# Moving the step sizes of blocks 2 and 3 into the scan loop of a state-space layer

**Profiler page.** How to read it: one execution, slowest core, us unless ns; L and a number is a source line. 1 busy time by engine, 2 the same in 40 slices (tenths; PEclk the granted TensorE clock), 3 DMA queues, 4 the chain that set the end, 5 groups by cost and what they waited for, 6 DMA issues and landing times. The chain is left out here.

```text
span 761.7 us, 10522 instructions
## 1 busy us (share of the span) xinstructions
PE 642.0 (84%) x3166; PEld 406.9 (53%) x3166; DVE 592.8 (78%) x1040; ACT 440.9 (58%) x792; POOL 476.7 (63%) x393
## 2 busy tenths in 40 slices
PE   8779776997699964488887999999999978899991
PEld 5333212352133410045535898999998954588860
DVE  6687889699998999999887776778797876344328
ACT  3566898686987887757772445545445331344420
POOL 4069699788998999999862423332435446265550
PEclk9889987999779997588999999999999999999997
DMA  7092344425144443944224844533433042444318
GB/s 189 23 213 61 76 94 111 111 48 136 38 111 110 111 111 89 246 102 95 49 86 113 254 140 149 177 126 109 154 119 116 20 119 94 133 154 163 114 36 298
DMA packets 61621, 91.35 MB, mean 120 GB/s; under 512 B 13589, under 2 KB 46552, under 8 KB 61566
## 3 DMA queue, kind: packets, MB, share of 16 engines
q1 hardware_dynamic: 52190, 76.19, 37.9%
q0 software_dynamic: 3936, 8.72, 3.1%
q10 hardware_dynamic: 5440, 5.77, 2.3%
HBM read 36.54 MB, written 22.62 MB: 78 GB/s over the span
## 5 line engine op out<-in xcount | busy, mean ns | idle before, releaser
L608 DVE TENSOR_TENSOR_SCAN h<-ps,hlast,b_in 128x512 f32<-128x512 f32 x256 | 306.7, 1260 | 11.7 <-ACT ps L499 10.8
L305 POOL TENSOR_TENSOR b_in<-rep,b_rep 128x1024 f32<-128x1024 f32 x126 | 294.6, 2365 | 32.2 <-DVE h L608 32.0
L499 ACT ACTIVATE ps<-rep,neg_a 128x512 f32<-128x512 f32 x256 | 170.8, 684 | 39.5 <-DVE h L608 38.6
L816 PE MATMUL ps<-h,pick 128*32 128x512 f32 x512 | 78.6, 691 | 41.0 <-DVE h L608 40.6
L649 PE MATMUL ps<-xnT,w_in 128*128 128x512 f32 x128 | 67.6, 678 | 13.8 <-ACT xnT L359 8.6
L1120 POOL DMA_INDIRECT rows_by_token<-yt,yrow x46 | 44.8, 975 | 41.9 <-issue 27.1
L1259 DVE TENSOR_TENSOR p_lo<-ps,p_hi 128x512 fp32r<-128x512 f32 x64 | 35.1, 592 | 36.0 <-ACT p_hi L1131 35.0
L1527 PE MATMUL ps<-v_hi,p_hi 128*128 128x256 f32 x208 | 59.9, 288 | 1.2 <-DVE x_res L1382 1.2
L816 PEld LDWEIGHTS ps<-h,pick 128*32 128x32 f32 x512 | 10.7, 114 | 90.8 <-DVE h L608 75.0
L1527 PE MATMUL ps<-v_lo,p_hi 128*128 128x256 f32 x208 | 58.4, 281 | 0.0
L1527 PE MATMUL ps<-v_hi,p_lo 128*128 128x256 f32 x208 | 58.2, 280 | 0.0
(11 more groups left out here) (269 smaller groups left out, 1373.9 us busy)
## 6 DMA issues: line engine op xcount, KB each, us to landing
rep<-dt_u SPq DMA_DIRECT2D x248, 128.0 KB, 2.4
mask_sb<-in_mask_BxSxS_ik_dram SPq DMA_DIRECT2D x16, 800.5 KB, 4.6
xt<-rows_by_block SPq DMA_DIRECT2D x23, 258.0 KB
rows_by_block<-pad SPq DMA_DIRECT2D x4, 1032.0 KB, 9.2
rows_by_token<-pad ACTq DMA_DIRECT2D x4, 1024.0 KB, 6.2
yb<-rows_by_token SPq DMA_DIRECT2D x4, 512.0 KB, 5.6
w_exp<-L_ffn_expert_gate_w_dram SPq DMA_DIRECT2D x15, 128.0 KB
w_exp<-n_L_ffn_expert_up_w_dram SPq DMA_DIRECT2D x15, 128.0 KB
```

The lines of the kernel that those rows point to most:

```text
L305: pool.tensor_tensor(b_in[:, (t - 1) % NB:(t - 1) % NB + 2, :], u_rep[:, n % 2, j - 1:j + 1, :], b_rep[q % 2][:, g, :].unsqueeze(1).to_bro ...
L499: act.activation(psA[:, t % NDA, :], dt_rep[:, n % 2, j, :], ACT.Exp, scale=neg_a[:, k:k + 1]).then_inc(exp_ready, 1)
L608: dve.tensor_tensor_scan(h[:, QC * (s % NH) + j, :], psA[:, t % NDA, :], b_in[:, t % NB, :], hlast[:, k:k + 1], ALU.mult, ALU.add).then_in ...
L816: last = pe.matmul(psY[32 * j:32 * j + 32, :], pick[:, :], h[:, QC * (s % NH) + j, :], start=False, stop=(g == NG - 1))
```

**Timings so far.**

| what | before |
|---|---|
| time, median of 3 runs | 764.85 us (763.4 to 765.8) |
| the profiled execution's own time, and its span | 763.4 us, 761.7 us |
| VectorE busy, share of the span | 592.8 us, 78% |
| 256 scans (VectorE), mean of one | 1260 ns |
| `step_bias`, its two operations (VectorE) | 0.74 and 0.69 us |
| `step_and_input`, its two operations (VectorE) | 0.68 and 0.69 us |
| a logarithm step, its two operations (ScalarE) | 0.61 and 0.63 us |
| an evacuation of B (`evac_b`, ScalarE) | 0.60 us |
| the DMA queues from 38 to 47 us | 212 GB/s, 0.88 busy |
| VectorE busy from 290 to 350 us | 59.35 us |

**Computes.**

```python
xz = x @ W_in                                  # x: layernorm, (1, 2048, 256)
x_proj, z = jnp.split(xz, 2, axis=-1)          # 512 channels each
x_conv = silu(causal_conv4(x_proj) + conv_b)
dt_in, B_ssm = jnp.split(x_conv @ W_x, 2, axis=-1)   # 16 and 16
dt = softplus(dt_in @ W_dt + b_dt)             # (1, 2048, 512)
A = -exp(A_log)                                # (512, 16)
# for every position, channel and state:
h = h * exp(dt * A) + dt * B * x_conv
y = h.sum(states)
out = ((y + x_conv * D) * silu(z)) @ W_out
```

**Change tried.**

- The first tiles of B are all evacuated ahead of the loop (`evac_b`), where before three of them stood in its first steps.
- `step_bias` for blocks 2 and 3 stands behind scans 1 and 2, the logarithm steps behind the exponentials of tiles 5 and 6, and `step_and_input` behind scans 6 and 7; before, all of them stood ahead of the first tile.
- SyncE's queue issues all four copies of group 1; before, ScalarE's queue issued two of them.
- `normalize(1)` stands ahead of the negations that make `neg_a`.

```diff
+LATE_ABS, LATE_EXP, LATE_STEP = (1, 2), (5, 6), (6, 7)
@@ SyncE
                 for j in range(QC):
-                    if n == 0 and j < 2:
+                    if n == 0 and j == 0:
                         spread(sp_, n, j, range(0, 2))
                     elif n or j != POOL_J:
                         spread(sp_, n, j)
@@ ScalarE
             act.wait_ge(u_ready, 1)
             spread(act, 0, 0, range(2, QC))
-            spread(act, 0, 1, range(2, QC))
-            evac_b(0, 0)
-            log_step(2)
-            log_step(3)
+            for g in range(NG):
+                evac_b(0, g)
             act.wait_ge(ident_ok, 2)
             act.activation(minus[:, :], ident[:, :], ACT.Copy, scale=-1.0).then_inc(minus_ready, 1)
             act.wait_ge(consts_ready, 1)
+            act.wait_ge(br_ready, NG)
             for t in range(TILES * NQ):
...
-                if 1 <= t < NG:
-                    evac_b(0, t)
-                if t < NG:
-                    act.wait_ge(br_ready, t + 1)
                 if t == KM:
                     act.wait_ge(v_evac, KM)
...
+                if t in LATE_EXP:
+                    log_step(2 + LATE_EXP.index(t))
                 for c, f in front_slots(t):
@@ VectorE
             moments(1)
+            normalize(1)
             dve.wait_ge(a_exp, 1)
             for r in range(QC):
...
             last.then_inc(consts_ready, 1)
-            normalize(1)
@@ VectorE, ahead of the loop
             step_and_input(0)
             step_and_input(1)
-            step_bias(2)
-            step_bias(3)
-            step_and_input(2)
-            step_and_input(3)
             for t in range(TILES * NQ):
...
                 dve.tensor_tensor_scan(h[:, QC * (s % NH) + j, :], psA[:, t % NDA, :], b_in[:, t % NB, :],
                                        hlast[:, k:k + 1], ALU.mult, ALU.add).then_inc(scanned, 1)
+                if t in LATE_ABS:
+                    step_bias(2 + LATE_ABS.index(t))
+                if t in LATE_STEP:
+                    step_and_input(2 + LATE_STEP.index(t))
```

**Forecast.** The first scan's wait for its replicated row, GpSimd's product and the step sizes, then TensorE's pace, were taken to bound the kernel. 764.9 us plus 0.3 and nothing from the rest gave 765.2 us, between 762.6 and 767.8.

**After the run.** The edit cost 0.58% of the run time.

| | before | after |
|---|---|---|
| median time | 764.04 us (761.51 to 767.14, 11 runs) | 768.8 us (765.64 to 771.66, 11 runs) |
| ratio | 1 | 1.0058, 95% interval 1.0034 to 1.0083 |
| profiled execution: time, span | 763.4 us, 761.7 us | 765.24 us, 763.5 us |
| VectorE busy | 592.8 us | 598.9 us |
| first scan | 46.73 us | 45.03 us |

The kernel became slower: the ratio is 1.0058, 4.4 us of 764, with an interval of 2.6 to 6.3 us (0.0034 to 0.0083 of 764 us), and the medians differ by 4.8 us. The profiled executions differ by less, 1.8 us, but up to the end of the scan stage they are alike step by step: 3.74 us later at the first gate, 3.48 us later at the last residual, and still 3.38 us later at a mask copy of the attention (605.65 against 609.03 us).

A forecast was written before the change was run, and what follows sets the result against it.

The forecast's parts named there:

- eight operations at 0.7 us, 5.6 us, taken up by 8.35 us of idle time: Between scans before the first gate: four moved pairs on VectorE add 5.6 us, absorbed by idle time, so VectorE isn't later than TensorE.
- The slack of 8.35 us: VectorE's idle time up to the first gate: 5.35 us in four or five short waits and 3.00 us at the gate.
- TensorE gives back exactly its 1.8 us: Before the first gate: TensorE starts 1.8 us earlier but loses it to ScalarE's late evacuations; gate stays at about 79 us.
- strongest way to a slower end: Late evacuations hold TensorE up beyond its 1.8 us lead: gate 3 us later, kernel 768 us; slower was given 0.27.
- The reordered normalization: Kernel start: normalize(1) waits for GpSimd until 12.9 us, the 0.86 us of negations follow it, so taps start 0.3 us later.
- the first scan starts earlier and brings nothing: Start of the scan loop: first scan at about 44.3 us, 2.4 us earlier, adding nothing to the sum.
- The second scan waits for its transfer: Second scan: its transfer's rows share a full queue as before, so it starts at about 48.2 us instead of 48.8.
- Behind the gate the shift is carried: After the first gate: VectorE runs nearly without waits; the gate itself was to stay at about 79 us.

**Why the prediction was wrong.**

The prediction was 765.2 us, no change, between 762.6 and 767.8 us; the kernel takes 768.8 us, a ratio of 1.0058 to before (1.0034 to 1.0083).

The main cause is the step sizes of blocks 2 and 3 inside the scan loop: with these alone put back ahead of the loop, and the rest of the change kept, the kernel took 763.9 us (ratio to before 0.9987, interval 0.9965 to 1.0009), and the first gate came at 78.15 us instead of 82.79. The moved operations of VectorE lasted up to four times as long in the loop as ahead of it, because they waited for GpSimd's products, and ScalarE's wait for one of them held TensorE up.

- **The step that failed first: eight operations at 0.7 us, 5.6 us, taken up by 8.35 us of idle time.** The durations had been read where GpSimd stood still; the one operation that met a product ahead of the loop had taken 1.23 us instead of 0.68 in the trace of before. In the loop GpSimd multiplies almost without a break, 2.35 to 2.81 us a product there, and VectorE's operations with two inputs in SBUF wait for the product that runs: 2.75, 2.73, 0.66 (begun ahead of a product) and 2.72 us for the four of step_and_input, and 1.00 and 0.89 us for the second of each step_bias. The two insertions behind scans 1 and 2 took 1.69 and 1.56 us from their start to the start of the next scan, those behind scans 6 and 7 5.44 and 3.35 us: 12.0 us instead of 5.6. The slack of 8.35 us was right, but 12.0 do not fit into it: VectorE became the bound at the gate. With GpSimd's products of tiles 8 to 21 cut to 32 of 512 positions, the rest left out, the same four operations of step_and_input took 0.66 to 0.69 us each, and VectorE waited 3.00 us for TensorE at the gate again, which came at 81.20 us. The Trainium skill, SBUF — State Buffer, section Who interferes with whom, says: "A DVE instruction with two SBUF inputs contends with a GpSimd instruction that reads SBUF". DVE is VectorE there. The trace agrees: the long operations above waited, and those that read one of their inputs from PSUM did not, the first of step_bias (0.72 to 0.75 us at all four places) and the scans (1.25 to 1.28 us in all 256).
- **TensorE gives back exactly its 1.8 us: the mechanism was right, the size wrong.** The forecast was a start 1.8 us earlier, all of it lost again to late evacuations by ScalarE. TensorE started on the second chunk 1.08 us earlier and did its last sums for the gate 1.68 us later (79.60 against 77.92 us), 2.8 us lost. The exponential of tile 4 waits 2.80 us for block 3's sum on VectorE, and the evacuations that TensorE needs stand behind it and behind the moved logarithms. With step_bias of blocks 2 and 3 ahead of the loop and all else kept, that wait was gone and TensorE's last sums for the gate began at 77.99 us instead of 79.60. The prediction had named this path as its strongest way to a slower end, with the gate 3 us later and 768 us. That these numbers lie near the measured ones is partly luck: alone, with GpSimd's products cut, this path put the gate at 81.20 us, and what set it at 82.79 us was VectorE, which was forecast to be there no later than TensorE.
- **The reordered normalization: 0.3 us forecast, three times as much at the taps.** The taps ended 1.03 us later, since the four negations, 0.86 us before, take 5.40 us beside GpSimd's product of 3.61 us, which normalize(1) releases just ahead of them; 0.72 us of it reaches the gate. With that order alone put back, the negations took 0.86 us again, the first gate came 0.72 us earlier and the kernel took 767.53 us. That they waited for that product is read from the times; no run changed the product. These negations read a single tensor from SBUF. The Trainium skill, SBUF — State Buffer, section Who interferes with whom, lists tensor_scalar among the operations that can enter a mode of two ports and then contend as well. The trace agrees with it: the longest of the four took 3.63 us, before the change 0.21.
- **Right in kind, off in size: the first scan starts earlier and brings nothing.** Forecast 44.3 us, measured 45.03 us against 46.73 before. The second scan waits for its transfer, as forecast, but it was to start at 48.2 us, 0.6 us earlier than before, and came at 49.51 us, 0.73 us later; with the order of normalize(1) put back it came at 48.78 us, as before. The first scan's lead became 3.19 us of idle time.
- **Behind the gate the shift is carried, as forecast, in this pair of executions.** 3.74 us at the first gate is 3.48 us at the end of the scan stage. The time from the first gate to the last residual was 328.2 to 331.1 us over the seven kernels, so a shift of this size is carried only to within 2.8 us.

The two mechanisms overlap. From the last step size of block 1 to the first gate, the change costs 3.02 us against before: cutting GpSimd's products gives back 1.91, making step_bias of blocks 2 and 3 ahead of the loop 2.26, and both 3.11 us. Putting all the moved step sizes back gives 4.81 us; the rest beyond both is TensorE's, which had a higher granted clock there. How the whole kernel's 4.8 us divides can't be told as finely, since its interval reaches from 2.6 to 6.3 us; the profiles account for 3.5 us at the end of the scan stage.

**What to carry to other kernels.**

An operation's duration belongs to its neighbours: before moving work of VectorE, look at what GpSimd does at the new place, and price an operation with two SBUF inputs there at its own time plus up to one GpSimd operation (here 0.7 us became 2.7). Such a wait shows as a longer operation, not as idle time before it, so look at the longest one and not only at the usual one. In this kernel idle time ahead of the loop, where the first product was awaited anyway (5.11 us), was cheaper to fill than as much idle time inside it. Starting the scans earlier was worth only what the second scan gained, here nothing.

**What the runs showed that was not expected.**

The granted clock of TensorE differed in stretches behind the edit, where the work is the same, and the end of the scan stage moved by more than some of the edits did. With step_bias of blocks 2 and 3 ahead of the loop and GpSimd's products of tiles 8 to 21 cut, the first gate came at 79.00 us as before (79.05), but the last residual at 410.05 us instead of 408.12. Busy time and granted clock of two stretches, the second from one gate to the next, before and then in that kernel:

```profile
79.00:104.00 25.00, 17.31 (x63) 5.75 (x64) 24.22 (x29) 21.29 (x41) 20.90 (x13) 0.92 0.46 105
...
343.92:365.81 21.89, 19.75 (x102) 12.09 (x102) 19.48 (x19) 17.67 (x32) 20.78 (x9) 0.88 0.49 110
```

```profile
79.00:104.00 25.00, 18.04 (x62) 5.72 (x62) 23.23 (x28) 20.14 (x39) 20.36 (x12) 0.86 0.41 94
...
344.15:367.72 23.57, 20.89 (x102) 13.21 (x102) 19.48 (x18) 17.56 (x32) 20.77 (x9) 0.85 0.47 105
```

The numbers behind the length are the busy time and count of PE, PEld, VectorE, ScalarE and GpSimd, TensorE's granted clock, the DMA share and GB/s. In the first stretch the granted clock is 0.92 against 0.86, and TensorE's first eight products take 5.29 us before and 6.43 us then. In the second the same work takes 23.57 us instead of 21.89, with the clock at 0.85 instead of 0.88. The longer stretch (23.6 instead of 21.9 us) appears in four of the five kernels that were tried beside before and after; it is missing after the change (21.90 us) and with only the order of normalize(1) put back. What sets it was not tried. A comparison near the edit, here at the first gate, is therefore sharper than the kernel's time.
